# Moving two turn-and-dots steps of each phase behind the two perceptron layers (DLRM tower, one core)

## The edit

In a phase other than the last, the eight turns and dots steps that stood behind picks 1, 2, 3, 4, 5, 6, 8, 10 (slots 0 to 5, 7, 9) stand behind picks 1, 2, 3, 4, 6, 7, 9, 10 (slots 0 to 3, 5, 6, 8, 9). The first layer (slot 6) and the second (slot 8) are put first in their slots, so the turn and the dots of the slot follow them. Where a pair has ten turns (the phase before the last), the turns keep a slot each, behind the layer in slots 6 and 8, and the dots go by the new slots. The first phase has no layers; only the slots differ there. The last phase keeps its order.

```diff
-SLOTS = [0, 1, 2, 3, 4, 5, 7, 9]
+SLOTS = [0, 1, 2, 3, 5, 6, 8, 9]
 SOON_TURNS = [0, 1, 2, 3, 4, 5, 8, 9]
 SOON_DOTS = [0, 0, 1, 2, 3, 4, 5, 7]
@@ -109,9 +109,12 @@
         between[SOON_DOTS[k] if last else SLOTS[k]].append(("dots", u, k))
     if u:
         between[4].append(("split", u - 1))
-        between[6].append(("mlp1", u - 1))
-        if not last:
-            between[8].append(("mlp2", u - 1))
+
+        if last:
+            between[6].append(("mlp1", u - 1))
+        else:
+            between[6].insert(0, ("mlp1", u - 1))
+            between[8].insert(0, ("mlp2", u - 1))
     if u >= 2:
```

## What the kernel has to compute

```python
e = jnp.stack([tbl_0[ids[:, 0]], ..., tbl_25[ids[:, 25]]], axis=1)
combined = jnp.concatenate([r_dense_features[:, None, :], e], axis=1)      # 2048 x 27 x 128
interactions = jnp.einsum('bfd,bgd->bfg', combined, combined)
z = interactions[:, iu, ju]                                                # upper triangle, 351 of a sample
h = jnp.concatenate([z, r_dense_features], axis=1)                         # 479
h = jnp.maximum(h @ W_top1 + b_top1, 0.0)                                  # 479 x 512
h = jnp.maximum(h @ W_top2 + b_top2, 0.0)                                  # 512 x 256
y = h @ W_top3                                                             # 256 x 1
```

## The kernel as it stood

| | |
|---|---|
| median of 3 runs | 370.17 us (369.72 to 370.93) |
| profiled execution | 369.67 us, span 367.9 us |
| PE busy | 330.6 us (90%) |
| VectorE (DVE) busy | 251.4 us (68%) |
| ScalarE (ACT) busy | 144.0 us (39%) |
| GpSimd (POOL) busy | 248.6 us (68%) |
| granted TensorE clock | 0.999 |

### One profiled run, no edit

The page is one execution under the profiler, slowest core; times in us unless marked ns, Lnnn a source line. Parts: engine busy times, 40 slices in busy tenths (PEclk is TensorE's granted clock), DMA queues, the critical chain, the costliest instruction groups (busy, mean ns, idle before and its releaser), DMA issues.

```text
span 367.9 us, 13642 instructions
## 1 busy us (share of the span) xinstructions
PE 330.6 (90%) x5904; PEld 301.0 (82%) x5904; DVE 251.4 (68%) x737; ACT 144.0 (39%) x261; POOL 248.6 (68%) x266
## 2 busy tenths in 40 slices
PE   0557679998999999999999999999999989899996
PEld 0546568986889998999899998999889988799984
DVE  2899999869979458855879467855777267731320
ACT  2445444354343334423434344423534434333232
POOL 3777777777777777777777777777777777770100
PEclk9999999999999999999999999999999999999999
DMA  8999733353636235532726245532663263423600
GB/s 229 284 277 266 209 122 98 121 154 90 169 82 163 77 104 126 156 84 76 178 78 160 76 141 114 138 80 83 167 173 70 74 176 92 98 64 68 89 20 3
DMA packets 67798, 46.24 MB, mean 126 GB/s; under 512 B 52159, under 2 KB 59343, under 8 KB 67738
## 3 DMA queue, kind: packets, MB, share of 16 engines
q1 hardware_dynamic: 54156, 16.05, 20.4%
q0 software_dynamic: 8272, 16.85, 16.4%
q10 hardware_dynamic: 5310, 12.45, 10.5%
HBM read 39.58 MB, written 5.76 MB: 123 GB/s over the span
## 4 chain that ended last, share of the span: by engine, by line
PE 80%; DVE 12%; issue 3%; ACT 3%; DMA 2%; ACTq 0%; DVEq 0%
PE ps_t L424 38%; PE ps_m L484 12%; PE ps_g L463 12%; DVE onehot L653 8%; PE ps_m L497 8%; PE ps_t L438 6%; DVE table_lo L661 3%; DMA ids_b<-in_ids_rows 2%; PE ps_g L458 2%; ACT xt L554 1%; PE ps_m L505 1%; DVE w_lo L661 1%; ACT xt L565 0%; ACT w_hi L596 0%; ACT table_hi L538 0%
## 5 line engine op out<-in xcount | busy, mean ns | idle before, releaser
L399 POOL DMA_INDIRECT x<-in_tbl,idx x256 | 246.6, 963 | 82.2 <-issue 75.6
L653 DVE TENSOR_SCALAR onehot<-ids_b,row_id 125x256 fp32r<-125x256 int32 x608 | 192.3, 386 | 51.1 <-PE ps_t L424 45.3
L424 PE MATMUL ps_t<-onehot,table_lo 125*128 125x256 f32 x608 | 156.9, 296 | 27.0 <-DVE table_lo L661 12.5
L424 PE MATMUL ps_t<-onehot,table_hi 125*128 125x256 f32 x608 | 148.0, 281 | 0.5 <-issue 0.5
L424 PEld LDWEIGHTS ps_t<-onehot,table_lo 125*128 125x128 f32 x608 | 115.1, 189 | 36.9 <-issue 18.2
L424 PEld LDWEIGHTS ps_t<-onehot,table_hi 125*128 125x128 f32 x608 | 115.4, 190 | 0.2
L554 ACT COPY xt<-ps_t 128x256 f32<-128x256 f32 x80 | 54.3, 679 | 133.5 <-PE ps_t L424 130.5
L463 PEld LDWEIGHTS ps_g<-xt 128*27 128x27 f32 x3584 | 40.7, 104 | 16.7 <-issue 14.6
L463 PE MATMUL ps_g<-xt 128*27 128x27 f32 x3584 | 50.6, 192 | 3.6 <-issue 2.1
L565 ACT COPY xt<-ps_t 128x512 f32<-128x512 f32 (+1 forms) x68 | 48.1, 708 | 0.7 <-issue 0.7
L438 PE MATMUL ps_t<-ident,x 128*128 128x128 f32 x256 | 39.3, 273 | 0.0
(11 more groups left out here) (48 smaller groups left out, 195.7 us busy)
## 6 DMA issues: line engine op xcount, KB each, us to landing
ids_b<-in_ids_rows ACTq DMA_DIRECT2D x16, 640.0 KB
arrived<-in_tbl SPq DMA_DIRECT2D x12, 448.0 KB
z_scratch<-zs SPq DMA_DIRECT2D x56, 87.8 KB
x<-in_tbl,idx POOLq DMA_INDIRECT x256
arrived<-z_scratch SPq DMA_DIRECT2D x32, 58.5 KB
dn<-in_dense_cols ACTq DMA_DIRECT2D x8, 128.0 KB, 2.1
arrived<-z_scratch SPq DMA_DIRECT2D x15, 52.0 KB
arrived<-in_w_pairs SPq DMA_DIRECT2D x1, 702.0 KB
```

The source lines that it names most:

```text
L399: pool.indirect_dma_start(x[:, n % XR, i, :], None, table, bass.IndirectOffsetOnAxis(ap=idx[:, v * TPP + tl, f:f + 1], axis=0))\
L424: mm = nc.tensor.matmul(ps_t[:, n % 2, 0:CW], tables[k][part][:, c * D:(c + 1) * D], onehot[0:VP, onehot_place(pn, c), :], start=(c == 0 a ...
L653: last = nc.vector.tensor_scalar(onehot[0:VP, onehot_place(pn, c), :], ids_k, row_id[0:VP, c:c + 1], None, ALU.is_equal)
```

## On the chip

| | before | changed |
|---|---|---|
| median, 8 runs each | 370.36 us | 373.03 us |
| lowest to highest | 369.72 to 371.44 us | 371.85 to 374.64 us |
| profiled execution, its span | 369.67 us, 367.9 us | 373.79 us, 372.0 us |

A forecast was written before the change was run, and what follows sets the result against it. TensorE was taken to bound the kernel, VectorE close behind; costs of 4.3, 2.4 and 0.5 us less 2.1 back gave 5.1, taken as 4.5 us, so 374.6 us, range 371.6 to 377.8.

The forecast's parts named there:

- VectorE can't finish the seventh pick's compares earlier: Sixth into seventh pick: one turn and dots step fewer ahead, VectorE's order fixed; about 1.1 us in each of four phases, 4.3 us.
- The ninth pick's compares wait behind the copy of the sixth dots step: Behind the first layer: ninth pick's second half ready about 3.4 us after the dots, wanted after 2.85; 0.6 us, four times.
- The phase of eight picks costs 0.5 us: In the phase with eight picks, the new order was claimed to cost about 0.5 us.
- The first phase gives 2.1 us back, as ScalarE rounds the weights sooner: First phase, bound by VectorE idling 2.77 us for rounded weights behind ScalarE's turn and dots copy; about 2.1 us back.
- The sum, 5.1 us, cut to 4.5 for the range's middle: Whole kernel: 4.3 + 2.4 + 0.5 - 2.1 = 5.1 us; part may hide in small gaps, so 4.5 taken.
- The gathers run without pause, with little over 1 us to spare: GpSimd: turns delayed past both layers may hold buffers for some us; the last turn has little over 1 us to spare.

## Looking back

### Why the prediction was right, and which terms were mis-sized

The forecast was 374.6 us, 4.5 us above the median then known of the kernel before, in a range of 371.6 to 377.8; measured were 373.03 against 370.36 us.

The main cause: a turn and a dots step (1.35 us of TensorE's work) were taken away from in front of the seventh pick, where TensorE then waits for VectorE's compares, and put behind the first layer, where nothing waits and they cost their full length. Over the four phases of ten picks with both layers, TensorE had 5.4 us less to do ahead of the first layer and reached it only 1.8 us earlier (90.5 against 92.4 us in sum); its waits at the seventh pick were 3.6 us in sum, against 0.9 before. Behind the layer the phases grew by 6.1 us. With this step moved alone the kernel took 375.31 against 371.28 us (1.0125, 1.0083 to 1.0167); with the second layer's step alone 369.81 against 371.28 us (0.9959, 0.9932 to 0.9985). With VectorE relieved, by compares over 16 of 256 columns for two picks and by a dots copy moved behind the ninth pick's compares, the changed order lengthened these phases by 1.0 us instead of 4.3, against the old order with the same narrow compares; the later copy alone gave 1.1 us of that, and 0.96 us of what is left is one wait for gathered rows. These phase times are of one profiled execution each. The times of the whole kernels don't show it (378.02 against 373.39 us), as both then wait for gathered rows, 11.6 and 6.3 us in all.

- **VectorE can't finish the seventh pick's compares earlier; predicted cost 4.3 us in four phases.** Right in mechanism and nearly in size: 5.4 less 1.8 is 3.6 us. It was read from one phase, in which TensorE already waited for the compares; in the other three the kernel before had no such wait, and so more slack, 0.45 us a phase on average and not 0.25.
- **The ninth pick's compares wait behind the copy of the sixth dots step; predicted 2.4 us.** The mechanism is there, but this is the term that was mis-sized most: behind the layer the phases grew by 6.1 us, 5.4 of it the moved work, so 0.7 us is left for this and all else. Picks eight and nine together took 4.18 us, and 3.93 with the copy moved behind the compares, and the stretch from the first layer to the next phase became 0.4 us shorter by that: 0.25 to 0.4 us a phase, not 0.6. The prediction added a latency of 0.25 us, read at the end of another wait, to compares that came, if late at all, hardly late: the copy began 0.1 us after the dots, and the eight compares behind it ended 2.9 us after the dots, not 3.4, with 2.85 wanted.
- **The phase of eight picks costs 0.5 us.** It took 1.0 us more (37.1 to 38.0 us), but kernels with the old order in this phase took 37.0 to 38.2 us, so no run shows a cost here.
- **The first phase gives 2.1 us back, as ScalarE rounds the weights sooner.** It gave 2.6 us (39.0 to 36.3 us); VectorE's wait for the rounded weights fell from 2.77 to 0.51 us. With this part alone the kernel took 369.83 against 371.28 us (0.997, 0.9943 to 0.9997). The phase was 3.3 us shorter there, but TensorE waited 3.0 us for gathered rows behind the phase of eight picks, and the phases between took 1.6 us more without such waits. In the whole change later phases are longer and TensorE never waits for gathered rows, so the gathers are not what hands this gain back.
- **The sum, 5.1 us, cut to 4.5 for the range's middle.** The medians moved by 2.7 us (370.36 to 373.03). Of the 2.4 us between sum and outcome, 1.7 belong to the ninth pick, 0.7 to the seventh, 0.5 to the first phase, and the phase of eight picks takes 0.5 back (1.7 + 0.7 + 0.5 - 0.5 = 2.4). These sizes are of one execution of each kernel, whose spans differ by 4.1 us, so that they add up to the medians is in part luck. The 0.6 us taken off the sum for small gaps had no row behind it and brought the forecast nearer by luck.
- **The gathers run without pause, with little over 1 us to spare.** True, and of more weight than the prediction gave it. Where the first phase alone was 3.3 us shorter, TensorE, which waits nowhere for gathered rows in the kernel before, had to wait for them four times, and the time came down by only 1.4 us.

What stays open: why the second layer's step alone came out 1.5 us faster between the medians, when its four phases were 0.5 us longer in the one profiled execution; why the changed kernel became slower, 377.38 us, when the compares of the seventh pick alone were narrowed, where the dots behind the first layer ended 1.6 us late; and how far single executions can be trusted, as those of the kernel before spread over 1.7 us in the comparison with the changed kernel and over 5.1 us (369.23 to 374.29) beside the steps moved alone.

### What to carry to other kernels

Where an engine with a short look-ahead (here one and a half picks) feeds TensorE, work placed between two of its products can be cover and not a cost; before moving such work, look whether the feeding engine has an extra duty there (here a 2 us split), since taking it away there saves little (here 1.8 of 5.4 us), and it costs its full length at the place it is moved to. Then check the engine that seems to wait for nothing: gathers at 1.25 us each, 256 times, end at 330.3 us, 2.5 us before TensorE's last turn, and a first phase 3.3 us shorter made TensorE wait for them. When an engine is relieved in an experiment, read the phases as well as the total: the relief can slow down a neighbour.

### What the runs showed of the hardware

- A gather on GpSimd takes 0.94 us, but 1.57 us where it starts beside VectorE's 0.95 us split, an operation with two SBUF inputs (before: gather at 154.42, split at 154.22). Beside a denser string of VectorE work, narrow compares and split without a pause, it took 2.52 and 2.61 us in two of four phases:

```profile
152.61 2.52 POOL L400 DMA_INDIRECT x<-in_tbl,idx  x1 [0.30 <-issue]
```

  This row is of the kernel before with two narrow picks. VectorE does less work there, and yet these gathers take longer. The Trainium skill, page "SBUF — State Buffer", section "SBUF: two separate sides", says that VectorE and GpSimd share one port pair as an exclusive lock, which a VectorE operation with two SBUF inputs takes against a GpSimd operation that reads SBUF. The trace agrees as far as the split goes, 1.57 against 0.94 us; which of the operations in the denser string hold GpSimd up was not tried. It need not be the split: in the changed kernel with the later copy one gather took 2.96 us (at 167.36) while VectorE ran nothing but full-width compares (from 166.97 on), beside which gathers took 0.94 us in the changed kernel.

- The end of a group of dots can come 1.6 us later than the modelled end in the records: with one narrow pick the copy of the dots behind the first layer started that much later in each of the four phases, against 0.1 us in the changed kernel. The order and number of TensorE's instructions are the same in both. The cause was not found; the ninth pick, whose compares stand behind that copy, starts 1.1 to 1.3 us later.
